# Half of the one-hot pick columns made on ScalarE instead of VectorE in a fused four-layer graph network

## The diff under test

The columns of picks 0, 1 and 2 of graphs 1 to 7 are made by ScalarE, in two passes over each chunk: Abs(running - wanted), then Relu(1 - that), which is 1 where the count equals `wanted` and 0 elsewhere. Picks 0 and 2 stand right behind the copy of x transposed in GAT layers 1 and 2, ahead of the exponentials; pick 1 stands behind the scaling of the values and the adjacency conversion in GAT layer 1. The compares of these picks leave VectorE's program. TensorE waits on a second semaphore, `hot_made`, for these picks. Graph 0 and picks 3 to 5 stay with VectorE. Four small constants are set by GpSimd at the start.

```diff
+def wanted(b, s):
+    return 2 * (gathered_slots(b) + s) + 1
...
+            def make_hot(b, q):                       # on ScalarE
+                per = T // CHUNKS
+                for c in range(CHUNKS):
+                    act.wait_ge(count_taken.sem, count_taken.at(b, per * (c + 1)))
+                    act.wait_ge(hot_used.sem, hot_used.at(b, CHUNKS * (q - 1) + c + 1))
+                    hot_apart.raised_by(nc.scalar.activation(
+                        hot[c][:, :, :], running[:, per * c:per * (c + 1), :], ACT.Abs, bias=minus_count[:, q:q + 1]))
+                    act.wait_ge(hot_apart.sem, hot_apart.at(b, CHUNKS * q + c + 1))
+                    hot_made.raised_by(nc.scalar.activation(
+                        hot[c][:, :, :], hot[c][:, :, :].bitcast(F32), ACT.Relu, scale=-1.0, bias=plus_one[:, 0:1]))
...
             def gat(b, slot, layer, in_loop):         # on ScalarE
                 take_xt(b, layer)
+                if exists(b, 1, B, in_loop):
+                    make_hot(b + 1, 2 * layer - 2)
                 act.wait_ge(row_psum.sem, row_psum.at(b, layer))
...
                 feed(b, slot, layer, 0, in_loop)
+                if layer == 1 and exists(b, 1, B, in_loop):
+                    make_hot(b + 1, 1)
...
             def pick(b, q):                           # on TensorE
-                    pe.wait_ge(hot_ready.sem, hot_ready.at(b, CHUNKS * q + c + 1))
+                    if isinstance(b, int) and b == 0:
+                        pe.wait_ge(hot_ready.sem, hot_ready.at(b, CHUNKS * q + c + 1))
+                    elif q < PICKED:
+                        pe.wait_ge(hot_made.sem, hot_made.at(b, CHUNKS * q + c + 1))
+                    else:
+                        pe.wait_ge(hot_ready.sem, hot_ready.at(b, CHUNKS * (q - PICKED) + c + 1))
...
             def gat(b, slot, layer, in_loop):         # on VectorE
                 if picks and layer == 1:
                     split_x(b + 1, 1 - slot)
-                    make_hot(b + 1, 0)
                 elif picks:
                     max_pick(b + 1, 1)
-                    make_hot(b + 1, 2)
...
                     max_pick(b + 1, 2 * layer - 2)
-                if picks and layer == 1:
-                    make_hot(b + 1, 1)
                 side_work(b, slot, f"gat {layer} heads", in_loop)
```

More of the change, by code:

```diff
@@ L141, in build_graph_layers @@
         minus_one = sb("minus_one", [P, 1])
+        plus_one = sb("plus_one", [P, 1])
+        minus_count = sb("minus_count", [P, PICKED])
         pack_w = sb("pack_w", [P, GP], BF16)
@@ L248, in build_graph_layers @@
         count_taken = signal("count_taken", 2 * T)
-        hot_ready = signal("hot_ready", 2 * PICKED * CHUNKS, first=2 * PICKED_FIRST * CHUNKS)
+        hot_made = signal("hot_made", PICKED * CHUNKS, first=0)
+        hot_apart = signal("hot_apart", PICKED * CHUNKS, first=0)
+        hot_ready = signal("hot_ready", PICKED * CHUNKS, first=2 * PICKED_FIRST * CHUNKS)
         hot_used = signal("hot_used", 2 * PICKED * CHUNKS, first=2 * PICKED_FIRST * CHUNKS)
@@ L312, in build_graph_layers @@
         block = ctx.enter_context(nc.Block())
-        N_CONST = 10 + GROUP
+        N_CONST = 11 + PICKED + GROUP
         loads = [(w0_sb[:, :, :], w0.rearrange("(h p) o -> p h o", p=P)),
@@ L403, in _ @@
             nc.gpsimd.memset(count_all[:, :], 2.0).then_inc(consts, 1)
+            nc.gpsimd.memset(plus_one[:, :], 1.0).then_inc(consts, 1)
+            for s in range(PICKED):
+                nc.gpsimd.memset(minus_count[:, s:s + 1], -float(wanted(1, s))).then_inc(consts, 1)
             steps = (count_through, 1), (count_rest, -1)
@@ L461, in take_count @@
                 if j == 0 and not (isinstance(b, int) and b == 0 and h == 0):
-                    act.wait_ge(hot_ready.sem, hot_ready.at(b, h * picked_slots(b) * CHUNKS))
+                    if h == 0 or isinstance(b, int) and b == 0:
+                        act.wait_ge(hot_ready.sem, hot_ready.at(b, h * PICKED_FIRST * CHUNKS))
+                    else:
+                        act.wait_ge(hot_made.sem, hot_made.at(b, PICKED * CHUNKS))
                 bank = side[:, 0:512] if h == 0 and j % 2 == 1 else spare[:, :]
                 count_taken.raised_by(nc.scalar.copy(running[:, j, :], bank))
+            def make_hot(b, q):
[8 more added lines that the diff above has]
+                        hot[c][:, :, :], hot[c][:, :, :].bitcast(F32), ACT.Relu, scale=-1.0, bias=plus_one[:, 0:1]))
             def feed(b, slot, layer, part, in_loop):
@@ L1054, in make_hot @@
                         hot[c][:, :, :], running[:, per * c:per * (c + 1), :],
-                        float(2 * (gathered_slots(b) + s) + 1), None, ALU.is_equal))
+                        float(wanted(b, s)), None, ALU.is_equal))
             def max_pick(b, q):
```

## The program it belongs to

```python
scores = jnp.where(mask, -jnp.arange(N), -inf)
vals, idx = jax.lax.top_k(scores, 25)          # the 25 lowest neighbour numbers
feats = jax.vmap(lambda x, i: x[i])(X, idx)
agg = jnp.where(valid[..., None], feats, -inf).max(axis=2)
...
x = _layernorm(x + _L0_gnn_ref(adj, x, ...))   # neighbour maximum, then a matmul
x = _layernorm(x + _L1_gnn_ref(x, adj, ...))   # GAT: softmax(leaky_relu(s1 + s2)) @ z
x = _layernorm(x + _L2_gnn_ref(x, adj, ...))   # GAT again
x = _layernorm(x + _L3_gnn_ref(x, adj, ...))   # attention, two steps with tanh
```

## Where the time went without the edit

| what | value |
|---|---|
| median time | 2069.22 us |
| profiled execution, its own time | 2056.89 us |
| profiled execution, span | 2055.2 us |
| PE busy | 1570.2 us (76%) |
| DVE busy | 1439.9 us (70%) |
| ACT busy | 680.9 us (33%) |
| POOL busy | 1358.2 us (66%) |
| gathers on POOL (L426) | 1336, mean 1014 ns, 1354.6 us in all |
| one-hot passes on DVE (L1053) | 132, mean 1233 ns, 159.2 us in all |
| busy share of POOL in the slices 3 to 36 of 40 | seven to eight tenths |

### Profiler output for the unedited kernel

One profiled execution on the slowest core, in us unless ns is written; L12 is line 12 of the kernel. 1 busy time (PEld: TensorE's weight loads), 2 busy tenths in 40 slices (PEclk: granted clock), 3 DMA queues, 4 the chain that ended last, 5 costly groups with the idle time before them and its releaser, 6 DMA issues.

```text
span 2055.2 us, 28031 instructions
## 1 busy us (share of the span) xinstructions
PE 1570.2 (76%) x9086; PEld 1179.2 (57%) x9086; DVE 1439.9 (70%) x3518; ACT 680.9 (33%) x1372; POOL 1358.2 (66%) x1358
## 2 busy tenths in 40 slices
PE   4666678796778787796788887796788887695777
PEld 3444466474665576474665666464665666474645
DVE  6645688776886688767876688767876788745531
ACT  4011123523244323533244323533244322522252
POOL 5753477777777776777777777777777777771000
PEclk9888978898899978998889988998889978997899
DMA  4111122423233322333224322333224321311010
GB/s 149 40 54 48 50 70 73 123 82 93 71 90 114 112 72 68 111 93 92 71 71 133 95 90 71 109 92 92 71 70 133 105 78 51 110 53 45 1 62 11
DMA packets 79675, 165.44 MB, mean 81 GB/s; under 512 B 24477, under 2 KB 41770, under 8 KB 79530
## 3 DMA queue, kind: packets, MB, share of 16 engines
q0 software_dynamic: 42752, 87.64, 15.7%
q1 hardware_dynamic: 36778, 75.98, 11.2%
HBM read 159.33 MB, written 4.19 MB: 80 GB/s over the span
## 4 chain that ended last, share of the span: by engine, by line
PE 31%; DVE 27%; POOL 14%; DVEq 10%; issue 9%; ACT 7%; DMA 1%; POOLq 0%; ACTq 0%
POOL gathered L426 13%; PE spare L689 9%; DVEq L65 7%; PE big L775 5%; DVE pooled L1024 4%; DVE probs_t L1128 4%; PE side L872 3%; DVE keys L962 3%; PE big L856 3%; DVE hot L1053 2%; PE big L846 2%; DVEq L967 1%; PE big L889 1%; PE big L822 1%; ACT adj_t L457 1%
## 5 line engine op out<-in xcount | busy, mean ns | idle before, releaser
L426 POOL DMA_INDIRECT gathered<-in_x_dram,rows x1336 | 1354.6, 1014 | 502.7 <-issue 432.5
L689 PE MATMUL spare<-hot,x_part 128*128 128x512 f32 x1056 | 313.1, 457 | 53.0 <-DVE best_t L1064 43.8
L1024 DVE TENSOR_REDUCE pooled<-gathered 128x128 f32<-128x2816 f32 (+1 forms) x64 | 304.0, 4749 | 40.3 <-DMA gathered<-in_x_dram,rows 38.1
L689 PEld LDWEIGHTS spare<-hot,x_part 128*128 128x128 f32 x1056 | 233.3, 227 | 117.8 <-DVE best_t L1064 51.4
L775 PE MATMUL big<-values,probs_t 128*128 128x129 f32 x2048 | 246.2, 283 | 0.0
L775 PEld LDWEIGHTS big<-values,probs_t 128*128 128x128 f32 x2048 | 243.1, 199 | 4.9
L1053 DVE TENSOR_SCALAR hot<-running 128x2048 fp32r<-128x2048 bf16 x132 | 159.2, 1233 | 82.0 <-PE spare L689 64.7
L1128 DVE SCALAR_TENSOR_TENSOR probs_t<-row_gain,col_gain,adj_t 128x1024 f32<-128x1024 f32 x128 | 158.0, 1304 | 22.9 <-ACT row_gain L508 22.9
L1175 DVE TENSOR_REDUCE neg_max<-big 128x1 f32<-128x1024 f32 x64 | 77.7, 1222 | 125.2 <-PE big L859 124.7
L856 PE MATMUL big<-xt,row_gain 128*128 128x512 f32 x256 | 134.4, 651 | 34.3 <-ACT adj_less L451 20.0
L872 PEld LDWEIGHTS side<-recip_diag,work 128*128 128x128 f32 x1024 | 128.3, 201 | 52.9 <-issue 43.2
(11 more groups left out here) (169 smaller groups left out, 2289.2 us busy)
## 6 DMA issues: line engine op xcount, KB each, us to landing
adj_in<-in_adj_dram SPq DMA_DIRECT2D x128, 512.0 KB, 3.6
gathered<-in_x_dram,rows POOLq DMA_INDIRECT x1336
xs<-in_x_dram SPq DMA_DIRECT2D x8, 512.0 KB, 4.2
out_dram<-xs SPq DMA_DIRECT2D x8, 512.0 KB, 3.3
w_sb<-in_L_gnn_W_dram SPq DMA_DIRECT2D x1, 128.0 KB
w_sb<-in_L_gnn_W_dram SPq DMA_DIRECT2D x2, 64.0 KB
probs_t<-in_L_gnn_W_dram SPq DMA_DIRECT2D x1, 64.0 KB
gat_w<-in_L_gnn_W_dram SPq DMA_DIRECT2D x1, 64.0 KB
```

The lines of the kernel that those rows point to most:

```text
L426: rows_gathered[t % RING].raised_by(pool.indirect_dma_start(out=gathered[:, t % RING, k * C:(k + 1) * C], out_offset=None, in_=x_rows, in_ ...
L689: last = nc.tensor.matmul(spare[:, :], x_parts[part][:, m, :], hot[c][:, j, :], start=(m == 0 and part == 0), stop=(m == T - 1 and part == ...
L1024: link(nc.vector.tensor_reduce(pooled[:, t, :], gathered[:, t % RING, 0:n * C].rearrange("p (k c) -> p c k", k=n), AX.X, ALU.max))
```

## Timing with the edit

The kernel now needs 1.7% less time.

The changed kernel takes 2029.12 us (median of four runs, 2026.84 to 2032.75), against 2069.04 us of the kernel before (median of four runs): a ratio of 0.9832, 95% interval 0.9804 to 0.9861. On a second chip it took 2031.14 us against 2062.34 us, 0.9848 (0.9810 to 0.9885). The change saves 40 us on the first chip and 31 us on the second. The two profiled executions took 2056.89 us before and 2031.20 us after; that of the kernel before is 12 us under its median. The profiles therefore account for 26 us, and the other 14 us of the first chip's 40 us stay open. Their granted clocks, 0.877 and 0.878 over the whole span, are alike.

The account below looks back on a forecast made before the run. The prediction took POOL's queue of gathers to bound the loop over graphs. It added 23 us for faster gathers and 7 us for waits, 30 us off, giving 2039 us; it predicted 2040 us, range 2028 to 2058.

Parts of the forecast that it names:

- The pace of the loop over graphs: Loop over graphs, 231 us each: POOL's gathers set the pace, POOL waiting for VectorE only 12 us in five graphs.
- Gathers slowed by the compares: Gathers under VectorE's hot passes: about 1.1 us lost a pick, 3.4 us a graph, 23 us over seven graphs.
- ScalarE's passes: Four added passes a pick: 1.9 to 2.0 us each, 8.3 us a pick with waits, not expected to slow gathers.
- The exponentials of the GAT layers: They start about 2 us earlier in layer 1, slightly less gain in layer 2; main chain about 6 us shorter a graph.
- 7 us for GpSimd's waits: Loop over graphs: most of POOL's 12 us of waiting for VectorE should go, 6 to 10 us, entered as 7.
- the chain gets shorter by more than the queue does: Each graph: main chain shortens by about 6 us, more than POOL's queue, whose gain was put at 3.4 us.
- Its other branch: Gathers in the loop: where they were slow for another reason than the hot pass, only about 10 us remain.

## Afterwards

### Why the prediction was right, and what its sum left out

**The main cause.** Two paths lead to the same place in each graph, the start of the gathers of tile 4, and they were almost equally long in the kernel before. One is the queue of gathers on GpSimd: 88 of them since the last gather of the graph before, about 1.25 us each with the gap behind it, plus what slow ones lose. The other is the chain over VectorE, ScalarE and TensorE, from that last gather through layer 0, GAT layer 1 and into GAT layer 2, where VectorE takes the maximum of tile 1 and so frees the buffer. Taking three hot passes off VectorE in each graph shortens both: in the mean of graphs 2 to 7 the queue went from 115.5 to 112.2 us and the chain from 116.4 to 109.8 us.

The sum of it shows in the loop, the stretch from the first to the last gather of graphs 1 to 7. Its excess, what the gathers take beyond 0.944 us each, was 68.9 us before and 44.0 us after; GpSimd waited for VectorE 9.3 us before and 1.5 us after; the rest of the loop was 1540.4 and 1540.3 us. Its length fell from 1618.6 to 1585.8 us.

Three variants of the changed kernel were measured on one chip, with the kernel before at 2062.34 us (all in us; queue and chain as means of graphs 2 to 7):

| what VectorE makes beside the changed kernel's work | time | loop | excess | waits | queue | chain |
|---|---|---|---|---|---|---|
| nothing | 2031.14 | 1588.6 | 46.7 | 1.5 | 112.8 | 109.2 |
| unused compares at the three old places | 2073.16 | 1627.0 | 80.6 | 6.1 | 116.7 | 117.1 |
| reductions of the same length there | 2060.02 | 1612.4 | 44.1 | 28.0 | 111.8 | 116.0 |
| unused compares at the end of a graph, in VectorE's idle time | 2055.54 | 1613.6 | 70.4 | 2.7 | 112.6 | 109.7 |

With the chain alone at its old length the loop is 23.8 us longer, and faster gathers bring only about 2 us against the kernel before. This half is shown by a run. The other half, a short chain with the gathers still slow, was not run: the compares at the end of a graph hold gathers behind tile 4, where only the queue runs, and lengthen the loop by 25.0 us. The lengths say that little would be left of the gain: the queue of 115.5 us would set the pace over a chain of 109.8 us, and only the 7.8 us of waits would go. That is an estimate from the two profiles.

**The pace of the loop over graphs.** The prediction said that GpSimd's gathers set it, since their waits were 12 us in five graphs (9.3 us without the usual 0.30 us in each). That was right for the kernel after and only half right before: small waits show that the other path isn't longer, not that it is shorter. The table of the kernel before calls GpSimd seven to eight tenths busy in slices 3 to 36; its page has 5, 3 and 4 tenths in slices 3 to 5, and from slice 6 on seven tenths, once six.

**Gathers slowed by the compares.** The prediction said that about 1.1 us a pick is lost under a hot pass, 23 us in all. Measured: 24.9 us less excess in the first pair of traces. In the kernel before, the slow gathers beside the compares of these three picks lose 25.3 us, 1.2 us a pick; those beside the compares that stay lose 26.5 us before and 26.9 us after. So the cause and the size were right. A gather that started under the first of two passes ended 0.12 us after the second of them, both in the kernel before and with the compares put back. The Trainium skill, "SBUF — State Buffer", in the box on DVE blocking DMA under "SBUF: two separate sides" and in the section "A bandwidth-pool intuition that's wrong", says that descriptors of a DMA issued from GpSimd can't be written while a VectorE instruction in a two-port mode holds the shared ports, and that the blocked one ends about 115 ns behind VectorE. In the kernel before, 43 gathers agree with that (0.12 to 0.13 us behind a compare); 22 others ended 0.81 to 0.82 us behind one, so for those the measurement decides. By the section "Who interferes with whom" of the same page of the Trainium skill, a VectorE instruction with at most one SBUF input outside these modes doesn't contend; the unused reductions of the third row of the table, with gathers at 0.94 us under them, agree.

**ScalarE's passes.** The prediction estimated 1.9 to 2.0 us a pass and 8.3 us a pick, and no slower gathers; the trace has 1.99 and 2.00 us, and 8.0 us from the first start to the last end. The Trainium skill, "ScalarE: Activation LUTs", section "What ACT_TABLE_LOAD costs", gives about 1990 ns for 2048 elements with a pointer bias, and the trace agrees. Of the 154 gathers beside ScalarE's passes in the changed kernel only three took 1 us or more, each of them beside a VectorE subtraction (`x_part`) too.

**The exponentials of the GAT layers.** The prediction said that they start about 2 us earlier in layer 1 and slightly less in layer 2. Measured in the graph at 740 us, from the start of the layer norm's `offset` instruction on VectorE to the exponentials: 14.5 us before and 12.0 us after in layer 1, 14.2 and 12.5 us in layer 2. From the first of these to the exponentials of layer 2 the chain is 6.4 us shorter (66.1 to 59.7 us); about 6 us was forecast.

**The sum.** The prediction added 23 us for the gathers and 7 us for GpSimd's waits. The two terms measured 24.9 and 7.8 us in the loop. It also said that the chain gets shorter by more than the queue does, which is what happened, but used that for the waits alone. What it left out is that the 23 us hang on it as well: where the reductions kept the chain long, the gathers were as fast as in the changed kernel and the time fell by 2 us, not 23, because waits of 28.0 us took their place. Its other branch, that about 10 us remain if the gathers aren't helped, was not tested.

**What the forecast left out.** In the profiled runs the changed kernel reaches the loop 9.0 us later than the kernel before (252.8 against 243.8 us). Up to there only four small constants are new; ScalarE's first one-hot pass starts at 277.0 us. TensorE's granted clock from 120 to 180 us of the span was 0.86 before and 0.75 after (1.0 is 2.4 GHz). The two rows, before and after:

```profile
120.00:180.00 60.00, 38.74 (x156) 25.47 (x157) 29.77 (x35) 10.87 (x18) 22.41 (x21) 0.86 0.22 67
```

```profile
120.00:180.00 60.00, 40.40 (x141) 26.47 (x141) 25.07 (x22) 10.87 (x18) 18.92 (x17) 0.75 0.21 64
```

(columns: window, its length, busy us of PE, PEld, DVE, ACT and POOL with instructions, granted clock, DMA share, GB/s). Over all six profiles the start of the loop goes with this clock: 243.8 and 244.8 us at 0.86, 248.2 at 0.80, 251.3 to 253.4 at 0.74 to 0.76. Why the clock was lower in some runs was not tested. The two profiled executions differ by 26 us where the medians of the first chip differ by 40 us; where the other 14 us lie stays open.

### What to carry to other kernels

Before a gain on one queue is counted, measure how long the other path to the same point is. If the queue waits for it now and then, as here for 0.8 to 4.5 us in four of seven graphs, the two may be balanced, and then shortening one alone pays little. In this kernel a compare of VectorE from SBUF to SBUF costs twice beside GpSimd's DMA queue, once as its own time and once as a gather held until it ends, and VectorE's idle time is no safe place for it. Moved to ScalarE the work took 8.0 us a pick instead of 2.4 us, and it still won, because ScalarE's hole was long enough.

### What the runs showed of the hardware

An idle VectorE that waits for gathers can't be filled with compares for nothing: six passes of 1.24 us in its idle time held three gathers in a row for 2.17 to 2.31 us instead of 0.94 us and lengthened the loop by 25.0 us. The form of the instruction makes the difference: two reductions of 1.21 us each over 128x1024 f32 in SBUF left both gathers under them at 0.94 us, where two compares of 1.23 us held one for 2.37 us. And the fixed part of the gathers' stretch repeats within 0.2 us in six profiles (1540.3 to 1540.5 us for 1232 gathers).

Where a gather starts decides how long a compare holds it. In the kernel before, the 22 gathers that started 0.1 to 0.6 us into a pass, and had no other pass right behind it, ended 0.81 to 0.82 us behind that pass. The 43 that started ahead of a pass, by up to 1.1 us, or in its first 0.02 us, ended 0.12 to 0.13 us behind it. So the gather that started 0.46 us into the pair of pick 1, and so ahead of its second pass, was held to the end of the pair (2.01 us). Beside the pair of pick 2 one gather, from 785.70 us, ended 0.12 us behind the first pass, and the next, from 787.54 us, 0.81 us behind the second; the pair itself:

```profile
785.90 2.36 DVE L1053 TENSOR_SCALAR hot<-running 128x2048 fp32r<-128x2048 bf16 x2
```

Compares aren't the only instructions that hold a gather. In each of the 14 GAT layers of the loop, one gather of the kernel before that started under the first 128x1024 `probs_t` pass (SCALAR_TENSOR_TENSOR) ended 0.81 to 0.82 us behind that pass; these lost 7.3 us together. The other seven passes of a layer held none, and why was not tested.
